# A vision-transformer block: the first layer norm turned before its mean is taken off, and one softmax maximum subtracted by TensorE

**Trace summary.** The page is one execution under the profiler, slowest core; times in us unless marked ns, Lnnn a source line. Parts: engine busy times, 40 slices in busy tenths (PEclk is TensorE's granted clock), DMA queues, the critical chain, the costliest instruction groups (busy, mean ns, idle before and its releaser), DMA issues.

```text
span 59.0 us, 1232 instructions; the slowest of 8 cores (57.1 to 59.0 us)
## 1 busy us (share of the span) xinstructions
PE 52.4 (89%) x393; PEld 38.1 (65%) x393; DVE 24.8 (42%) x66; ACT 24.6 (42%) x41; POOL 39.5 (67%) x28
## 2 busy tenths in 40 slices
PE   0997996998899999798999999999999999999900
PEld 0315243684599875565866666669697987999800
DVE  1000004377489588863170368875124402350020
ACT  0000193007154979939891572178063560240000
POOL 4940000031999796999999999999999999900000
PEclk9999999999999999999999988888899999999999
DMA  0399999999999997999999999941000000000002
GB/s 0 69 333 125 264 269 324 325 345 331 333 327 303 324 347 258 336 308 289 297 272 356 317 347 336 361 189 44 0 0 0 0 11 0 0 0 0 0 0 51
DMA packets 3921, 11.49 MB, mean 195 GB/s; under 512 B 609, under 2 KB 1154, under 8 KB 3916
## 3 DMA queue, kind: packets, MB, share of 16 engines
q1 hardware_dynamic: 3680, 11.16, 59.9%
q10 hardware_dynamic: 236, 0.26, 2.0%
HBM read 11.35 MB, written 0.08 MB: 194 GB/s over the span
## 4 chain that ended last, share of the span: by engine, by line
PE 64%; DVE 11%; DMA 9%; issue 6%; ACT 1%; POOL 1%; ACTq 1%; DVEq 1%; POOLq 0%
DMA rows<-in_rows 9%; PE ps L624 7%; PE ps L625 7%; PE ps L629 7%; PE ps L455 6%; PE ps L457 6%; PE ps L456 6%; PE ps L642 4%; PE ps L516 3%; PE ps L652 3%; PE ps L526 2%; PE ps L451 2%; PE ps L546 2%; DVE row_max L747 2%; PE ps L586 2%
## 5 line engine op out<-in xcount | busy, mean ns | idle before, releaser
L851 POOL TENSOR_TENSOR wide_lo<-raw,wide_hi 128x1024 fp32r<-128x1024 f32 x15 | 35.2, 2373 | 0.9 <-ACT wide_hi L371 0.9
L371 ACT ACTIVATE wide_hi<-raw 128x1024 fp32r<-128x1024 f32 x15 | 15.6, 1051 | 5.4 <-DMA raw<-in_wide 4.8
L846 POOL TENSOR_TENSOR rstd<-veps,neg_half 74x1 f32<-74x1 f32 x3 | 1.6, 546 | 10.4 <-DVE veps L706 8.6
L451 PE MATMUL ps<-zeros 128*128 128x512 bf16 x20 | 7.2, 477 | 1.6 <-DVE zeros L693 1.6
L455 PE MATMUL ps<-wide_hi,hid_t_hi 128*74 128x256 f32 x28 | 8.1, 290 | 0.0
L456 PE MATMUL ps<-wide_lo,hid_t_hi 128*74 128x256 f32 x28 | 7.9, 283 | 0.0
L457 PE MATMUL ps<-wide_hi,hid_t_lo 128*74 128x256 f32 x28 | 7.9, 283 | 0.0
L624 PE MATMUL ps<-wide_hi,x2t_hi 128*74 128x512 f32 x16 | 6.9, 429 | 0.0
L625 PE MATMUL ps<-wide_lo,x2t_hi 128*74 128x512 f32 x16 | 6.6, 416 | 0.0
L822 DVE TENSOR_TENSOR hid_t_lo<-ps,hid_t_hi 128x296 fp32r<-128x296 f32 x7 | 3.2, 465 | 7.8 <-ACT hid_t_hi L432 7.8
L432 ACT ACTIVATE hid_t_hi<-ps 128x296 fp32r<-128x296 f32 x7 | 2.8, 417 | 8.0 <-PE ps L642 8.0
(11 more groups left out here) (98 smaller groups left out, 72.6 us busy)
## 6 DMA issues: line engine op xcount, KB each, us to landing
raw<-in_wide SPq DMA_DIRECT2D x16, 512.0 KB, 16.8
w_qk<-in_w_qk SPq DMA_DIRECT2D x1, 768.0 KB, 8.7
embed_in<-in_embed SPq DMA_DIRECT2D x2, 336.0 KB, 4.8
w_v<-in_w_v SPq DMA_DIRECT2D x1, 512.0 KB, 12.9
embed_in<-in_embed SPq DMA_DIRECT2D x2, 168.0 KB, 6.4
w_o<-in_w_o SPq DMA_DIRECT2D x1, 256.0 KB, 11.7
gam_bet<-in_gam_bet ACTq DMA_DIRECT2D x1, 128.0 KB, 6.4
const<-in_const SPq DMA_DIRECT2D x1, 69.5 KB, 6.9
```

Source lines behind the costliest of these rows:

```text
L371: act.activation(wide[0][:, i % SPLIT], raw[:, i % RAW], ACT.Copy).then_inc(wide_hi, 1)
L451: pe.matmul(ps[:, bank, :], zeros[:, 0:P], zeros[:], start=True, stop=True)
L851: pool.tensor_tensor(wide[1][:, i % SPLIT], raw[:, i % RAW], f32(wide[0][:, i % SPLIT]), ALU.subtract).then_inc(wide_lo, 1)
```

**Starting point.**

| | before |
|---|---|
| time, median of 3 | 60.49 us (60.31 to 60.51) |
| the profiled execution's own time | 60.55 us |
| its span, slowest core (the cores: 57.1 to 59.0) | 59.0 us |
| PE busy | 52.4 us (89%) |
| POOL busy | 39.5 us (67%) |
| DVE busy | 24.8 us (42%) |
| ACT busy | 24.6 us (42%) |
| PE's share of the chain that ended last | 64% |

**Reference program.**

```python
h = tok(x)              # patches @ W + b, class token, positions, layer norm with gamma and beta
h = h + attn(_layernorm(h))
h = h + ffn(_layernorm(h))

def _layernorm(x, axis=-1, eps=1e-05):
    m = jnp.mean(x, axis=axis, keepdims=True)
    v = jnp.var(x, axis=axis, keepdims=True)
    return (x - m) / jnp.sqrt(v + eps)

# attn: 16 heads of 16 columns; one query, two sets of keys and values (short, long)
scores = jnp.einsum('bhqd,bhkd->bhqk', q, k) / jnp.sqrt(jnp.float32(hd))
if bias is not None:                      # short only: -|i - j| * (1 - decay_factor)
    scores = scores + bias[None, None]
attn = jax.nn.softmax(scores, axis=-1)
...
out = alpha * out_short + (1.0 - alpha) * out_long
return out @ Wo

# ffn: 32 experts, sigmoid gates, the best 4 of each token kept
scores = jax.nn.relu(jnp.einsum('nd,edf->nef', xt, keys)) * gate_full[:, :, None]
out = jnp.einsum('nef,efv->nv', scores, values)
```

**Change tried.**

- PE turns h1 itself, not the centred rows. ACT copies the turned rows from PSUM to h1_t, ahead of its first make_high. PE spreads the 74 means over all partitions by a transpose, and DVE subtracts them from h1_t into xct.
- The bias products of image 1 are divided: the first half comes before the turns, the second between the transposes of mean and reciprocal deviation. The zeros products ahead of the turns (two) and behind them (two) are gone.
- Row maxima are written negated. Image 0's is added by DVE as before; image 1's is added by PE, as a product of the identity with the maxima, 370 columns wide, accumulated in the score bank between the first two and the other value products.
- The four zeros products between the probability turns are gone; the product of the identity with h1 stands in their place, ahead of the turns of image 1.

```diff
--- before.py
+++ after.py
@@ -177,7 +177,6 @@
 
 
         h1 = sb("h1", [T, D])
-        xc = sb("xc", [T, D])
         stats = sb("stats", [T, 3, 6])
         mv = sb("mv", [T, 3, 2])
         veps = sb("veps", [T, 3])
@@ -187,6 +186,7 @@
         bias = sb("bias", [P, 2 * N])
         pick = sb("pick", [P, N + P])
         mix = sb("mix", [P, 4])
+        h1_t = sb("h1_t", [P, DK, T])
         xct = sb("xct", [P, DK, T])
         xt = sb("xt", [P, DK, P])
         mask_std = sb("mask_std", [P, HH, T])
@@ -224,15 +224,15 @@
             sem(n) for n in ("zeros_done", "pads_done", "pick_padded", "pick_ready"))
         dve_step = sem("dve_step")
         mix_exp, mix_ready, bias_ready = sem("mix_exp"), sem("mix_ready"), sem("bias_ready")
-        tok_done, var_ready, rstd_ready, rstd_spread, h1_ready, xc_ready, xc_turned, xt_ready = (
-            sem(n) for n in ("tok_done", "var_ready", "rstd_ready", "rstd_spread", "h1_ready", "xc_ready",
-                             "xc_turned", "xt_ready"))
+        tok_done, var_ready, rstd_ready, rstd_spread, h1_ready, mean_ready, h1_turned, h1_t_kept, mean_spread, xt_ready = (
+            sem(n) for n in ("tok_done", "var_ready", "rstd_ready", "rstd_spread", "h1_ready", "mean_ready",
+                             "h1_turned", "h1_t_kept", "mean_spread", "xt_ready"))
         xct_ready, mask_ready = sem("xct_ready"), sem("mask_ready")
         x2t_hi, x2t_lo, x2_neg_ready = sem("x2t_hi"), sem("x2t_lo"), sem("x2_neg_ready")
         q_done, k_done, q_masked, k_copied, s_done = (
             sem(n) for n in ("q_done", "k_done", "q_masked", "k_copied", "s_done"))
-        max_done, sub_done, exp_done, sum_done, inv_done = (
-            sem(n) for n in ("max_done", "sub_done", "exp_done", "sum_done", "inv_done"))
+        max_done, sub_done, sub_done_pe, exp_done, sum_done, inv_done = (
+            sem(n) for n in ("max_done", "sub_done", "sub_done_pe", "exp_done", "sum_done", "inv_done"))
         p_turned, p_copied_act, p_copied_dve, v_done, v_copied, pv_done, o_copied = (
             sem(n) for n in ("p_turned", "p_copied_act", "p_copied_dve", "v_done", "v_copied", "pv_done", "o_copied"))
         p_ready = sem("p_ready")
@@ -260,6 +260,7 @@
         attended_ps = ps[0:T, ATTENDED_BANK, 0:D]
         turned_ps = ps[:, 1, 0:DK * T].rearrange("p (k t) -> p k t", k=DK)
         rstd_ps = ps[:, 0, 0:T]
+        mean_spread_ps = ps[:, 2, 256:256 + T]
         centred_ps = ps[:, CENTRED_BANK, 0:DK * T].rearrange("p (k t) -> p k t", k=DK)
         q_ps = ps[:, 2, 0:DK * T].rearrange("p (k t) -> p k t", k=DK)
         logit_ps = ps[0:T, LOGIT_BANK, 0:E]
@@ -386,7 +387,10 @@
                                scale=mix[0:KEYS, 3:4]).then_inc(v_copied, 1)
 
             def exps(b):
-                act.wait_ge(sub_done, b + 1)
+                if b == 0:
+                    act.wait_ge(sub_done, 1)
+                else:
+                    act.wait_ge(sub_done_pe, 1)
                 act.activation(score_groups(b), score_groups(b), ACT.Exp).then_inc(exp_done, 1)
 
             def copy_turned(u):
@@ -394,6 +398,8 @@
                 to, src = copy_probs(*UNITS[u])
                 act.activation(to, src, ACT.Copy).then_inc(p_copied_act, 1)
 
+            act.wait_ge(h1_turned, 1)
+            act.activation(h1_t[:], turned_ps, ACT.Copy).then_inc(h1_t_kept, 1)
             make_high(0)
             make_high(1)
             copy_keys(0)
@@ -459,15 +465,14 @@
             pe.wait_ge(zeros_done, 1)
             keep_clock(6, EMBED_IDLE_BANK)
 
-            def add_bias(b):
-
-                for half in range(DK):
-                    for t, first, row, count in SEGMENTS[half]:
-
-                        n = SLOT if t == SHARED else P
-                        pe.matmul(score_rows(b, t, first, n), pick[:, row % N:row % N + n],
-                                  bias[:].rearrange("p (r n) -> p r n", r=2), start=t == 0,
-                                  stop=False, skip_group_check=True)
+            def add_bias(b, half):
+
+                for t, first, row, count in SEGMENTS[half]:
+
+                    n = SLOT if t == SHARED else P
+                    pe.matmul(score_rows(b, t, first, n), pick[:, row % N:row % N + n],
+                              bias[:].rearrange("p (r n) -> p r n", r=2), start=t == 0,
+                              stop=False, skip_group_check=True)
 
             for i, (a, z) in enumerate(EMBED_PARTS):
                 pe.wait_ge(embed_landed[i], 16)
@@ -485,20 +490,22 @@
             keep_clock(2, NORM_IDLE_BANK)
             pe.wait_ge(pick_ready, 1)
             pe.wait_ge(bias_ready, 1)
-            add_bias(0)
-            add_bias(1)
-            keep_clock(2, NORM_IDLE_BANK)
+            add_bias(0, 0)
+            add_bias(0, 1)
+            add_bias(1, 0)
 
             pe.wait_ge(const_landed, 16)
-            pe.wait_ge(xc_ready, 1)
+            pe.wait_ge(h1_ready, 1)
             for k in range(DK):
-                mm = pe.transpose(turned_ps[:, k, :], xc[:, k * P:(k + 1) * P], constant("ident")[0:T, 0:T])
-            mm.then_inc(xc_turned, 1)
+                mm = pe.transpose(turned_ps[:, k, :], h1[:, k * P:(k + 1) * P], constant("ident")[0:T, 0:T])
+            mm.then_inc(h1_turned, 1)
+
+            pe.wait_ge(mean_ready, 1)
+            pe.transpose(mean_spread_ps, mv[:, 1, 0:1].to_broadcast([T, P]), constant("ident")[0:T, 0:T]).then_inc(mean_spread, 1)
+            add_bias(1, 1)
 
             pe.wait_ge(rstd_ready, 2)
             pe.transpose(rstd_ps, rstd[:, 1:2].to_broadcast([T, P]), constant("ident")[0:T, 0:T]).then_inc(rstd_spread, 1)
-
-            keep_clock(2, NORM_IDLE_BANK)
 
             pe.wait_ge(xct_ready, 1)
             pe.wait_ge(w_qk_landed, 16)
@@ -522,15 +529,23 @@
                 for half in range(DK):
                     pe.wait_ge(k_copied, half + 1)
                     for t, first, row, count in SEGMENTS[half]:
-                        last = half == DK - 1 and t == NT - 1
+                        last = half == DK - 1 and t == NT - 1 and b == 0
                         mm = pe.matmul(score_rows(b, t, first, count), q_own[:, b, half, row:row + count], kt[:, half, b],
                                        start=False, stop=last, skip_group_check=True)
                 mm.then_inc(s_done, 1)
+
+            def less_max_late():
+
+                pe.wait_ge(max_done, B)
+                pe.matmul(score_groups(B - 1), constant("ident"), of_groups(row_max, B - 1), start=False, stop=True,
+                          skip_group_check=True).then_inc(sub_done_pe, 1)
 
             pe.wait_ge(w_v_landed, 16)
             pe.wait_ge(pads_done, 1)
             for b in range(B):
                 for r in range(2):
+                    if b == 0 and r == 1:
+                        less_max_late()
                     for k in range(DK):
                         n = SLOT if r == 0 else N
                         mm = pe.matmul(v_ps(b)[r * SLOT:r * SLOT + n], xt[:, k, b * N:b * N + n], w_v[:, k, r, :],
@@ -571,10 +586,9 @@
                 pe.matmul(centred_ps[:, k, :], constant("ident"), xct[:, k, :], start=k == 0, stop=False, skip_group_check=True)
             turn_probs(0)
             turn_probs(1)
-            keep_clock(4, NORM_IDLE_BANK)
+            pe.matmul(attended_ps, constant("ident")[0:T, 0:T], h1[:], start=True, stop=False)
             turn_probs(2)
             turn_probs(3)
-            pe.matmul(attended_ps, constant("ident")[0:T, 0:T], h1[:], start=True, stop=False)
             weigh_values(0)
             weigh_values(1)
 
@@ -702,7 +716,12 @@
 
             def moments(which, src):
                 chain(dve.bn_stats(stats[:, which], src))
-                chain(dve.bn_aggr(mv[:, which], stats[:, which]))
+                aggregated = dve.bn_aggr(mv[:, which], stats[:, which])
+                if which == 1:
+                    aggregated.then_inc(mean_ready, 1)
+                    dve.wait_ge(mean_ready, 1)
+                else:
+                    chain(aggregated)
                 dve.tensor_scalar(veps[:, which:which + 1], mv[:, which, 1:2], EPS, None, ALU.add).then_inc(var_ready, 1)
 
 
@@ -715,13 +734,14 @@
             dve.scalar_tensor_tensor(h1[:], hg_ps, rstd[:, 0:1], gam_bet[:, 1, :], ALU.mult, ALU.add).then_inc(h1_ready, 1)
             dve.wait_ge(h1_ready, 1)
             moments(1, h1[:])
-            dve.tensor_scalar(xc[:], h1[:], mv[:, 1, 0:1], None, ALU.subtract).then_inc(xc_ready, 1)
+            dve.wait_ge(h1_t_kept, 1)
+            dve.wait_ge(mean_spread, 1)
+            dve.tensor_tensor(xct[:], h1_t[:], mean_spread_ps.rearrange("p (o t) -> p o t", o=1).to_broadcast([P, DK, T]),
+                              ALU.subtract).then_inc(xct_ready, 1)
 
             dve.wait_ge(mix_exp, 1)
             chain(dve.tensor_scalar(mix[:, 1:2], mix[:, 0:1], 1.0, None, ALU.add))
 
-            dve.wait_ge(xc_turned, 1)
-            dve.tensor_copy(xct[:], turned_ps).then_inc(xct_ready, 1)
```

(5 more changed lines are left out.)

**Outcome.** The edit cost 10.2% of the run time.

| | before | changed |
|---|---|---|
| time, median (all runs) | 60.5 us (60.31 to 60.67, 4 runs) | 66.48 us (66.41 to 66.92, 4 runs) |
| ratio | | 1.102, 95% interval 1.093 to 1.111 |
| span of the slowest core, profiled execution | 59.0 us | 64.9 us |
| mean granted clock of the eight cores, profiled execution | 0.962 to 1.000 | 0.886 to 0.894 |

The account below looks back on a forecast made before the run. PE's own list was taken to bound the kernel: 0.45 us gained before the queries, 1.20 in against 1.22 out, then up to 0.8 us cut by ACT to 0.4 at the end: 60.49 - 0.4 = 60.1 us, range 59.6 to 60.5.

Parts of the forecast that it names:

- The zeros products counted as time on the path only: PE: four zeros products between queries and image 1's turns go, 0.86 us; queries can start where two others stood, about 15.4.
- the strongest way to the other side: TensorE at half clock for about 1 us of attention work, ending near 61.1 us; any end over 0.3% slower 0.13.
- The queries 0.45 us earlier: PE, norm stage: queries start about 15.4 instead of 15.84, limited by POOL's reciprocal deviation ending at 15.13; 0.45 us gained.
- The maximum on PE at 0.62 us plus 0.15 us of waiting: PE, before image 1's turns: subtracting the second maximum costs 0.62 us by its columns, plus about 0.15 us waiting for it.
- 1.20 us in against 1.22 us out: PE, queries to image 1's turns: h1 product, subtraction and wait replace zeros products and idle time; the 0.45 us gain stays.
- The chain stays on PE from the embedding on, with short visits to DVE: Embedding through experts: the last-ending chain stays on PE, with short DVE and ACT visits, so PE's earlier gains reach the end.
- ACT's next tile ahead of the copy of ot: Behind the turns: ACT's 1.06 us make_high ends about 27.3 before ot's copy; of up to 0.8 us, 0.35 to 0.45 survives.

Follow-up runs that it names:

- the norm's part of the change alone: Changed kernel's norm stage with two zeros products kept ahead of the turns, both maxima on DVE, probability-turn order as before; against the kernel before: 59.91 us against 60.42.

**Why the prediction was wrong.**

The prediction was 60.1 us, 59.6 to 60.5, faster with 0.68. Measured was 66.48 us, 1.10 times the time before. The main cause: taking the zeros products out of the norm stage let TensorE's granted clock fall to 1.2 GHz, from about 16.3 to 29.9 us of the slowest core, through queries, keys, scores and values. Four such products taken from the same places in the kernel before, with nothing else changed, gave 65.75 us and a low clock on 32 of 32 cores; two of them put back into the changed kernel, ahead of the turns, left none of 80 cores below 0.93, and the undisturbed executions came to a ratio of 0.995 (0.989 to 1.001). Five of the ten executions had one core with a smaller fall (mean clock 0.946 to 0.972), so the median of all ten was still 61.88 us.

Point by point:

- **The zeros products counted as time on the path only (wrong, and the main failure).** The prediction read four of them as 0.86 us of filler that goes and two as what stood in the queries' way. For those of the norm the clock was named, as the strongest way to the other side, but with 1 us for about 1 us of work at half clock, and the chance of any slower end was 0.13. The size was wrong by its length: once down, the clock stayed down for 13.6 us (16.3 to 29.9) on the slowest core and for as long on the seven others. The same stretch, from the queries to the end of the values, took 15.36 us at the low clock and 9.24 us (15.90 to 25.14) in the changed kernel with two zeros products back. That is 6.1 us, as much as the whole loss of 6.0 us.
- **Why it stayed down (open).** Behind the fall came 74-column products for nearly 10 us, and on all eight cores the clock rose only 2.9 to 4.6 us behind the start of the 256- and 370-column ones. This is what the rows show in order of time; that the width ended it was not tested. The length speaks against the place in the work as the only cause: it was 13.6 to 13.7 us on all eight cores though the fall began at different places, and in the kernel before without its four zeros products it was 13.6 to 13.7 us on six cores and 10.2 us on two. The Trainium skill, "TensorE: Matmul & The Clock Gate", section "What's actually happening", says that the throttled state is the default and that activity releases it. The trace agrees with that only in part: PE was busy without a pause from 16.3 to 29 us while the clock stood at 0.50, and it returned to 1.00 only behind the wide products.
- **The queries 0.45 us earlier (right in kind, a little large).** POOL's reciprocal deviation did set their start: PE's transpose of it started 0.16 us behind POOL's end in the changed kernel (15.75 against 15.59) and 0.15 us behind it before (15.28 against 15.13). Measured against h1 the queries came 0.34 us earlier, and with the norm's part of the change alone 0.32 us reached the experts.
- **The maximum on PE at 0.62 us plus 0.15 us of waiting, balanced by what goes (wrong).** With the maximum on PE as the only change its product took 0.82 us in the chain. The larger miss is the value products: 1.90 us unbroken, 1.01 + 1.85 = 2.86 us with the maximum between the first four and the other twelve of the sixteen matmuls in the trace. So the stretch grew by 1.78 us instead of 0.77. The value products of the short set write 64 rows, those of the long set 37 rows above them, and at 0.12 us apiece they are faster than the 256-column products of the output projection, which write 74 rows (0.87 us for four, 0.22 each). The Trainium skill, "TensorEngine Tiling (Array Packing)", section "Overview", says that the array can be reconfigured into independent tiles for small matrices. No run here shows the tiles themselves. That neighbours of different rows overlap, and that the maximum in the midst leaves the first four and, at the other end, the last four of the sixteen without a partner, fits 0.25 each for the first four and 0.15 on average for the other twelve. It is argued from these durations; no run moved the maximum to another place.
- **1.20 us in against 1.22 us out, so the turns of image 1 keep the 0.45 us (wrong by 0.9 us).** In the changed kernel with two zeros products back ahead of the turns, on a core at full clock, they started 12.68 us behind the statistics of h1, against 12.22 us before: 0.46 us later instead of 0.45 us earlier. With the maximum on PE as the only change the kernel took 61.56 us against 60.42. All parts together at full clock were not faster: with all four zeros products back the ratio was 1.000 (0.995 to 1.005) and the cores at full clock spanned 58.06 us against 57.61.
- **The chain stays on PE from the embedding on, with short visits to DVE (wrong in this stretch).** Before, the chain that ended last ran over DVE from 20.22 to 24.12 us, from the first row maximum to the probabilities, and PE had 0.36 us to spare ahead of the turns. So PE could be lengthened there by that much, not by the 1.78 us that the maximum cost.
- **ACT's next tile ahead of the copy of ot (right).** In the changed kernel make_high starts at 33.53 and the copy at 34.64, 1.11 us later, so there ACT sets when ot is copied. The chain that ended last of the changed kernel (start us, us, what):

```profile
33.53 1.05 ACT wide_hi L372
...
34.64 0.24 ACT ot L425
```

**What to carry to other kernels.**

Work without a result is not free to take away: before a filler goes, read the granted clock in the stretch behind it, and price a fall by the whole stretch that may run at the low clock (here 13.6 us, 6.1 us lost), not by the filler's own time. The place of the filler counts: two products ahead of the turns left none of 80 cores below a mean clock of 0.93, two at the end of the norm stage left 9 of 40 there. Where a metric is the slowest of several cores, count cores: with 9 of 40 cores at the low clock the kernel took 66.42 us, with 26 of 32 it took 66.48. An accumulating product put on a busy PE costs its own time and what it breaks up: products that ran in 1.90 us together took 2.86 us apart.

**What the runs showed of the hardware that was not expected.**

**The clock fell with no long wait before it, and on some cores only.** In the changed kernel PE's longest wait in the norm stage was 0.49 us and it was busy 1.51 of the 2 us from 14 to 16 on the slowest core, and 26 of 32 cores fell; the other six ran the same program in the same executions and kept the clock. The kernel before was busy 1.53 of the same 2 us and kept it, with two pairs of zeros products in its norm stage. Without those two pairs, where the longest wait was 0.80 us, 32 of 32 fell.

**PE stops now and then inside the weighted values, for no reason that the trace shows, and the clock can fall behind it.** On core 1 of the changed kernel with two zeros products back ahead of the turns (timeline, the name in brackets is what ended the idle time; "issue" is time in which the profile shows nothing that PE waited for):

```profile
27.97 1.23 PE L580 MATMUL ps<-probs_t,v_pad 101*32 101x37 f32 x62
...
30.33 0.23 PE L580 MATMUL ps<-probs_t,v_pad 101*32 101x37 f32 x2 [1.14 <-issue]
```

And the same core in stretches, the clock as the third column from the right:

```profile
28.00:30.00 2.00, 1.07 (x63) 0.90 (x63) 0.53 (x1) 1.39 (x3) 1.32 (x2) 1.00 0.95 274
30.00:31.00 1.00, 0.66 (x6) 0.57 (x6) 0.00 (x0) 0.35 (x2) 1.00 (x1) 1.00 0.95 332
31.00:32.00 1.00, 1.00 (x7) 0.95 (x7) 0.00 (x0) 1.00 (x2) 0.67 (x2) 0.65 0.97 328
32.00:35.00 3.00, 3.00 (x9) 1.71 (x8) 1.60 (x6) 1.72 (x2) 2.51 (x2) 0.55 1.00 322
```

Nothing in the trace shows those last two matmuls waiting for an input. A stop of 1.42 us on one core of the execution with all four zeros products of the norm back was followed by a fall too (62.2 us, clock 0.970); stops of 0.44, 0.59, 0.67 and 0.87 us elsewhere were not. A core between 0.93 and 0.98 occurred in 5 of 10 runs with the two products ahead of the turns back, in 1 of 10 with all four back, in 1 of 4 of the norm's part alone, and in 1 of the 25 later runs of the kernel before. (The four cores at 0.962 to 0.975 in its first profiled execution are another matter: they stood at 0.81, not at half clock.) Whether the missing four zeros products between the turns make this fall more likely was not isolated: they are gone both where it came in 5 of 10 runs and where it came in 1 of 10. What stops PE stays open.
